# Order of the routing and of the first token group's outputs in a two-layer decoder with mixture of experts

## The diff under test

Seven things change together.

1. DVE takes the logits of group one ahead of the last add of the step before, chooses ahead of the fourth chunk's normalised rows, and computes both groups' positions ahead of most adds of the shared expert. TensorE's ranks of group one come ahead of the fourth chunk's transposes, into banks that the logits use (RANK).
2. ScalarE runs the silu of the shared expert's first chunk earlier, and the second group's exponential ahead of the third chunk's silu.
3. Ten scatters of the second group, not four, go ahead of the tiles, and the other six go behind tiles 1, 3, 5, 7, 9 and 11, not two behind every three tiles up to the seventeenth.
4. The gate weights (exponential, reciprocal, product) are computed ahead of the tiles.
5. The first group's outputs are loaded as soon as its last tile is stored, into y_first, which lies in the memory of xs.
6. DVE adds them into X (take_first), and takes the statistics and the first chunk's normalisation, beside tiles 30 to 46 (beside_tile).
7. Layer 1 starts with the first chunk normalised; DVE's loop takes experts and statistics only from the third chunk on and normalises from the second on, with retain ahead of take_experts.

```diff
@@ gpsimd
-                for m in range(4):
+                for m in range(10):
                     scatter(1, m)
                 for i in range(NTI):
...
-                    if i % 3 and i < 18:
-                        scatter(1, 4 + 2 * (i // 3) + i % 3 - 1)
+                    if i % 2 and i < 12:
+                        scatter(1, 10 + i // 2)
+                    if i == Y_TILE + 8:
+                        ln_pool(pool, s4, 0)
@@ tensor
                 route_in(2)
+                ranks(0)
                 turn_x(3)
                 route_out(2)
                 route_in(3)
+                route_out(3)
                 up(1)
-                route_out(3)
                 down(0)
-                ranks(0)
                 up(2)
                 down(1)
+                ranks(1)
                 up(3)
-                ranks(1)
                 down(2)
                 down(3)
@@ scalar
                 gate_exp(0)
+                silu(0)
                 turned_x(2)
                 routed(2)
                 turned_x(3)
-                silu(0)
                 routed(3)
                 silu(1)
+                gate_exp(1)
                 silu(2)
-                gate_exp(1)
                 silu(3)
                 act.wait_ge(s3["route"], TILE_STEP * NR_G)
+                act.activation(wgt[:, 1], wgt_gap[:], ACT.Exp, scale=0.5).then_inc(s3["gap_exp"], 1)
@@ vector
                 stats3(2)
+                logits_top(0)
                 scale_add(B - 1)
-                logits_top(0)
                 stats3(3)
                 ln_rows(dve, s3, 2, xr)
+                choose(0)
                 ln_rows(dve, s3, 3, xr)
-                choose(0)
-                add_shared(0)
                 positions(0)
                 logits_top(1)
-                add_shared(1)
                 choose(1)
+                add_shared(0)
                 positions(1)
-                add_shared(2)
-                add_shared(3)
+                for c in range(1, NCH):
+                    add_shared(c)
...
+                dve.wait_ge(s3["gap_exp"], 1)
+                dve.tensor_scalar(wgt[:, 0], wgt[:, 1], 1.0, None, ALU.add).then_inc(s3["wgt_ready"], 1)
...
+                def take_first(u):
+                    c, k, n = u // 8, u % 8 // TPC, u // 8 * TPC + u % TPC
+                    if u % 8 == 0:
+                        dve.wait_ge(s4[f"y_in{c}"], 16)
+                    if k:
+                        dve.wait_ge(s4["y_added"], u - TPC + 1)
+                    dve.scalar_tensor_tensor(X[:, n, :], y_first[:, n, ts(k, D)], wgt[:, k, n:n + 1], X[:, n, :], ALU.mult, ALU.add).then_inc(s4["y_added"], 1)
...
+                def beside_tile(u):
+                    if 0 <= u < 8:
+                        take_first(2 * u)
+                        take_first(2 * u + 1)
+                    if u in (8, 9, 14, 15):
+                        c = u // 12
+                        first_stats(c, u % 2 * 2)
+                        first_stats(c, u % 2 * 2 + 1)
+                    if u in (10, 16):
+                        first_means(u // 12)
+                    if u in (12, 13):
+                        first_apply(2 * u - 24)
+                        first_apply(2 * u - 23)
                 for i in range(NTI + 2):
                     if i < NTI:
                         blocks.append(tile_in(i))
                     if i >= 2:
                         tile_out(i - 2, blocks[i - 2])
+                    beside_tile(i - Y_TILE)
@@ sync
                 for i in range(NY):
+                    sp.wait_ge(s3[f"y_out{i}"], 16 * ((GTI - 1 - i) // NY + 1))
+                for c in range(2):
+                    sp.dma_start(y_first[:, ts(c, TPC)], ...).then_inc(s4[f"y_in{c}"], 16)
+                for i in range(NY):
                     sp.wait_ge(s3[f"y_out{i}"], 16 * ((NTI - 1 - i) // NY + 1))
-                for c in range(NCH):
+                for c in range(2, NCH):
                     sp.dma_start(y_tok[:, ts(c, TPC)], ...).then_inc(s4[f"y_in{c}"], 16)
@@ vector, layer 1
                 for k in range(NCH + 4):
-                    for lag, part in ((0, take_experts), (0, lambda c: ln_stats(dve, s4, c)), (1, retain), (2, inner_stats), (3, gate), (0, lambda c: ln_apply(dve, s4, c)),
-                                      (2, inner_apply), (4, add)):
-                        if 0 <= k - lag < NCH:
+                    for lag, part, begin in ((1, retain, 0), (0, take_experts, 2), (0, lambda c: ln_stats(dve, s4, c), 2), (2, inner_stats, 0), (3, gate, 0),
+                                             (0, lambda c: ln_apply(dve, s4, c), 1), (2, inner_apply, 0), (4, add, 0)):
+                        if begin <= k - lag < NCH:
                             part(k - lag)
```

More of the change, by code:

```diff
@@ L87, in prog @@
         TOK, NUM = (0, 1), (6, 5)
-        LOGIT, DOWN = (6, 5), (4, 6)
+        LOGIT, RANK, DOWN = (6, 5), (6, 5), (4, 6)
         V_STEP = 13
@@ L400, in prog @@
             "xT_ps", "xnT_ready", "r1_ps", "r1_ready", "ones_ready", "lg_ps", "route", "exp_ready", "up_ps", "hid_ready", "down_ps", "x_added", "prio_set",
-            "consts", "xs_set", "xs_stored", "w_in", "rank_ps", "row_end", "xs_ps", "xsT_ready", "t_up_ps", "t_hid", "t_down_ps", "y_ready",
+            "consts", "xs_set", "xs_stored", "w_in", "rank_ps", "row_end", "gap_exp", "wgt_ready", "xs_ps", "xsT_ready", "t_up_ps", "t_hid", "t_down_ps", "y_ready",
             *[f"xs_in{i}" for i in range(len(LOADS))])})
@@ L443, in prog @@
         loc = lambda n, sh, d=F32: stage.enter_context(nc.sbuf_tensor(n, sh, d))
+        Y_TILE = 30
+        y_first = xs[:].rearrange("p n d -> p (n d)")[:, 0:2 * TPC * 2 * D].rearrange("p (n d) -> p n d", d=2 * D)
+        sems.close()
+        s4 = ln_sems("s4")
+        s4.update({n: sem("s4_" + n) for n in (
+            "xT_ps", "xnT_ready", "proj_ps", "gate_ready", "lam_row_ready", "ret_ready", "y_ready", "yT_ps", "bn2_ready", "mv2_ready",
+            "ve2_ready", "rstd2_ready", "yn_ready", "ynT_ps", "zlin_ready", "z_ready", "o_ps", "x_added", "y_in0", "y_in1", "y_in2", "y_in3", "y_added")})
         with nc.Block() as block:
@@ L548, in _ @@
                 root(4)
+                for e in range(E):
+                    pool.memset(prio[:, e:e + 1], float(E - e)).then_inc(s3["prio_set"], 1)
+                pool.wait_ge(s3["prio_set"], E)
                 ln_pool(pool, s3, 1)
@@ L554, in _ @@
                 ln_pool(pool, s3, 3)
-                for e in range(E):
-                    pool.memset(prio[:, e:e + 1], float(E - e)).then_inc(s3["prio_set"], 1)
-                pool.wait_ge(s3["prio_set"], E)
                 xr_bits = xr.bitcast(I32)
@@ L794, in down @@
                         if c:
-                            pe.wait_ge(s3["route"], 2)
+                            pe.wait_ge(s3["route"], POS_STEP[0] - 3)
                     pe.wait_ge(s3["hid_ready"], IC * c + IC)
@@ L804, in ranks @@
                 def ranks(g):
-                    if g:
-                        pe.wait_ge(s3["route"], TILE_STEP * (g - 1) + 27)
-                    else:
+                    if g == 0:
                         pe.wait_ge(s3["consts"], 3)
-                        pe.wait_ge(s3["xnT_ready"], NCH)
                     pe.wait_ge(s3["route"], TILE_STEP * g + HOT_STEP)
                     flat = hot[:].rearrange("p n e -> p (n e)")
-                    pe.matmul(PS[:, 7, 0:NN * E], tri[:], flat, start=True, stop=True)
-                    pe.matmul(PS[:, 7, NN * E:2 * NN * E], ones_sq[:], flat, start=True, stop=True).then_inc(s3["rank_ps"], 1)
+                    pe.matmul(PS[:, RANK[g], 2 * P:2 * P + NN * E], tri[:], flat, start=True, stop=True)
+                    pe.matmul(PS[:, RANK[g], 3 * P:3 * P + NN * E], ones_sq[:], flat, start=True, stop=True).then_inc(s3["rank_ps"], 1)
                 turn_num(B - 2)
@@ L1238, in positions @@
                     dve.wait_ge(s3["rank_ps"], g + 1)
-                    got = PS[:, 7, 0:NN * E].rearrange("p (n e) -> p n e", e=E)
+                    got = PS[:, RANK[g], 2 * P:2 * P + NN * E].rearrange("p (n e) -> p n e", e=E)
                     row = lambda t: t[:].rearrange("p e n -> p (e n)")
@@ L1242, in positions @@
                     tiles = ts(g, GTI)
-                    step(dve.tensor_copy(tot[:], PS[:, 7, NN * E:2 * NN * E].rearrange("p (n e) -> p e n", e=E)))
+                    step(dve.tensor_copy(tot[:], PS[:, RANK[g], 3 * P:3 * P + NN * E].rearrange("p (n e) -> p e n", e=E)))
                     step(dve.tensor_tensor_scan(row(inc), row(keep), row(tot), 0.0, ALU.mult, ALU.add))
@@ L1290, in _ @@
                     t.then_inc(s2["v_ready"], 1)
+                dve.wait_ge(s3["gap_exp"], 1)
+                dve.tensor_scalar(wgt[:, 0], wgt[:, 1], 1.0, None, ALU.add).then_inc(s3["wgt_ready"], 1)
+                dve.wait_ge(s3["wgt_ready"], 1)
+                dve.reciprocal(wgt[:, 0], wgt[:, 0]).then_inc(s3["wgt_ready"], 1)
```

(46 more changed lines are left out.)

## What the kernel has to compute

```python
x = x + L0_attn(layernorm(x)); x = x + L0_xattn(layernorm(x), ctx)
# L0_ffn, xf = layernorm(x):
logits = relu(xf @ Wr1 + br1) @ Wr2 + br2
gates = softmax(logits); tg, ti = top_k(gates, 2); tg = softmax(tg / 2)
out = silu(xf @ Ws1 + bs1) @ Ws2 + bs2                 # shared expert, hidden 512
for e in range(8):
    h = silu(xf @ We1[e] + be1[e]) @ We2[e] + be2[e]   # expert, hidden 512
    out = out + sum(tg * (ti == e))[:, None] * h
x = x + out
# L1_attn, x normalised again:
q, v = x @ Wq.T, x @ Wv.T; state = scan(v, lam)
y = layernorm(q * state) * silu(x @ Wg.T); x = x + y @ Wo.T
x = x + L1_xattn(...); x = x + L1_ffn(...)
```

## Where the time went without the edit

| what | value |
|---|---|
| median of 3 runs | 761.66 us (758.89 to 763.28) |
| the profiled execution's own time | 762.29 us |
| its span, first to last instruction | 760.5 us |
| busy: PE / DVE / ACT / POOL | 501.5 / 473.2 / 287.9 / 265.3 us |
| mean granted TensorE clock | 0.803 |
| scatters of rows (L568) | 32, 984 ns each |
| scatters of tile outputs (L595) | 46, 958 ns each |
| start of the first tile's transpose | 305.84 us |
| start of tile 24's transpose (second group) | 357.71 us |
| start of the last output's scatter | 409.19 us |

### One profiled run, no edit

How to read it: one execution, slowest core, us unless ns; L and a number is a source line. 1 busy time by engine, 2 the same in 40 slices (tenths; PEclk the granted TensorE clock), 3 DMA queues, 4 the chain that set the end, 5 groups by cost and what they waited for, 6 DMA issues and landing times. The chain is left out here.

```text
span 760.5 us, 11248 instructions
## 1 busy us (share of the span) xinstructions
PE 501.5 (66%) x3597; PEld 350.7 (46%) x3597; DVE 473.2 (62%) x1134; ACT 287.9 (38%) x572; POOL 265.3 (35%) x319
## 2 busy tenths in 40 slices
PE   2299687788287797896994575347868788590006
PEld 2165576664154466896994234112433333240006
DVE  1283799884377636342443878477768772576984
ACT  1124200001584441453553101114657477167544
POOL 1510244453166417475453213632223201007700
PEclk9555999899597999898997767556999899695558
DMA  6590000000343301314113400222222200000001
GB/s 159 126 138 1 1 0 0 0 0 2 102 142 92 111 11 52 114 54 119 34 33 117 74 0 0 81 67 77 66 80 67 74 3 4 0 1 0 0 0 55
DMA packets 47119, 39.14 MB, mean 51 GB/s; under 512 B 5894, under 2 KB 41930, under 8 KB 47066
## 3 DMA queue, kind: packets, MB, share of 16 engines
q1 hardware_dynamic: 44058, 33.14, 16.2%
q0 software_dynamic: 3008, 5.34, 2.2%
HBM read 24.68 MB, written 12.53 MB: 49 GB/s over the span
## 5 line engine op out<-in xcount | busy, mean ns | idle before, releaser
L1932 DVE TENSOR_REDUCE neg_max<-PS 128x4 f32<-128x1024 f32 x64 | 76.5, 1222 | 27.1 <-PE PS L1600 26.3
L1789 ACT ACTIVATE pt<-PS 128x1024 f32<-128x1024 f32 x64 | 65.5, 1024 | 47.8 <-PE PS L1625 47.6
L1026 ACT ACTIVATE hid<-PS,b1T 128x128 f32<-128x128 f32 x184 | 52.4, 368 | 67.2 <-PE PS L869 66.3
L488 POOL TENSOR_TENSOR qs<-state,qT 128x1024 f32<-128x1024 f32 x16 | 38.0, 2388 | 89.0 <-DVE state L1108 72.3
L595 POOL DMA_INDIRECT y_dram<-hid,xs x46 | 44.1, 958 | 44.0 <-DVE hid L1311 39.5
L1108 DVE TENSOR_TENSOR_SCAN state<-rhoT,upd 128x256 f32<-128x256 f32 x64 | 54.8, 916 | 1.2
L869 PE MATMUL PS<-hid 128*128 128x128 f32 x368 | 52.4, 288 | 0.3
L674 PE MATMUL PS<-wo_rep,qs 128*128 128x128 f32 x256 | 38.0, 319 | 19.2 <-POOL qs L488 19.2
L877 PE MATMUL PS<-w2a,hid 128*128 x368 | 49.9, 280 | 0.6 <-ACT hid L1026 0.6
L869 PEld LDWEIGHTS PS<-hid 128*128 128x128 f32 x368 | 47.7, 203 | 0.8 <-DVE hid L1302 0.7
L674 PEld LDWEIGHTS PS<-wo_rep,qs 128*128 128x128 f32 x256 | 36.6, 232 | 22.3 <-issue 22.3
(11 more groups left out here) (341 smaller groups left out, 1186.6 us busy)
## 6 DMA issues: line engine op xcount, KB each, us to landing
max_bc<-max_dram SPq DMA_DIRECT2D x8, 512.0 KB, 4.0
xs_dram<-pad_rows SPq DMA_DIRECT2D x4, 774.0 KB, 13.4
parts_dram<-qk_parts SPq DMA_DIRECT2D x8, 384.0 KB, 3.2
w2a<-in_L_ffn_We SPq DMA_DIRECT2D x8, 256.0 KB, 5.5
w1a<-in_L_ffn_We SPq DMA_DIRECT2D x1, 2048.0 KB, 9.1
y_tok<-y_dram SPq DMA_DIRECT2D x4, 512.0 KB, 5.5
xs<-xs_dram SPq DMA_DIRECT2D x2, 774.0 KB, 7.3
q_st<-parts_dram SPq DMA_DIRECT2D x16, 96.0 KB
```

The costliest lines, as they stand in the source:

```text
L488: pool.tensor_tensor(qs[g][:], state[g][:], qT[:, ds(b * T, T)].unsqueeze(1).broadcast_to([P, HALF, T]), ALU.mult).then_inc(s1[f"qs{g}"], 1)
L1026: act.activation(hid2[i % 2][:, k, :], PS[:, i % 2, ts(k, P)], ACT.Silu, bias=b1T[:, ds(now + k, 1)]).then_inc(s3["t_hid"], 1)
L1789: act.activation(pt[n % NPB][:], PS[:, 4:6, :].rearrange("p h (n t) -> p h n t", t=T), ACT.Exp).then_inc(s5["exp_ready"], 1)
L1932: dve.tensor_reduce(neg_max[:, :, :, g].rearrange("p n h -> p h n"), PS[:, ts(f % 2, HG), :].rearrange("p h (n t) -> p h n t", t=T), axis= ...
```

## Measured

New time over old: 0.9695, so faster.

| | before | after |
|---|---|---|
| median of 4 runs | 760.27 us (757.09 to 763.28) | 736.6 us (733.96 to 741.03) |
| ratio after to before, 95% interval | | 0.9695 [0.9631, 0.976] |
| the profiled execution's own time, span | 762.29, 760.5 us | 736.02, 734.3 us |
| mean granted TensorE clock | 0.803 | 0.816 |

The account below looks back on a forecast made before the run. The prediction took three stretches, before, within and after the expert tiles, each bound by something else: 761.7 - 6 (ahead) - 9 (border) + 4.5 (work beside tiles) - 12 (behind) = 739 us, between 728 and 750.

Parts of the forecast that it names:

- Ahead of the tiles: Before the first expert tile: scatters about 15 us earlier remove TensorE's 5.75 us load wait and some slow matmuls; gain 6 us.
- 1 us for the gate weights: Ahead of the tiles: the added weight arithmetic costs about 1 us, already taken off the 6 us gain there.
- The border: Between the two groups: earlier scatters remove TensorE's 7.13 us wait for rows and about 2 us slow restart; gain 9 us.
- The work beside the last 16 tiles: Last 16 tiles: DVE has some 0.25 us spare for about 0.6 us extra work; 0.3 us a tile, 4.5 us cost.
- the row of 0.56 us: In a 1.9 us tile: DVE's 0.56 us ahead of the weight copy, claimed to be a register load, not free time.
- Behind the tiles: After the last tile: the 3.88 us load and two chunks' sums, statistics and normalisation leave DVE's path; gain 12 us.
- one wait of 3 us for the second chunk's projection: Behind the tiles: the second chunk's projection becomes a new wait of about 3 us, within the 12 us term.

## Review

### Why the prediction was right in its time, and wrong in two of its terms and part of a third

The forecast was 739 us, from 761.7 - 6 - 9 + 4.5 - 12; measured were 736.6 us, where the kernel before took 760.27. The main cause is that waits went from the path that sets the end, in three places, while the engines do the same work: about 8 us ahead of the first expert tile, 9 us at the border between the two token groups, and 7 to 8 us behind the last tile. Two terms were wrong in opposite directions, by 4.1 and 4.6 us, and cancelled, which was luck.

- **Ahead of the tiles, forecast 6 us: near in size, half right in its mechanism.** The first tile's eviction moved from 312.10 to 304.32 us, 7.8 us. The scatters started 14 us earlier (15 forecast), and most of that could not be used, since TensorE was still at the shared layer and the value projection until 296. The forecast took the gain to be TensorE's wait of 5.75 us for the first rows and left the shared layer's time as it was. The wait went, but a new one of 2.97 us, for DVE behind its adds and the gate weights, came in its place, so that the stretch from the start of the value projection to the first eviction got only 3.6 us shorter. The other 4.2 us came from the shared layer, which ended sooner: TensorE no longer waited there 2.20 us for ScalarE's silu and 1.49 us for DVE's choice, and eight matmuls behind the first of these waits took 3.70 us in place of 5.40. With the old order alone put back, the kernel took 748.1 us, and the three waits returned (2.20, 1.48 and 5.73 us). The forecast charged 1 us for the gate weights; what it did not see either is that their exponential also moved a table load of ScalarE (1.28 us) behind the first tile's matmuls, where it delays the first silu.
- **The border, forecast 9 us: right.** The three intervals between evictions around it took 15.25 us before and 5.97 after, so 9.3 us less. With only the old pacing of the scatters put back, TensorE's wait of 7.13 us returned and the kernel took 749.7 us. This wait costs more than its length, because the matmuls behind it ran at nearly half the speed: eight took 1.92 us and later ones 1.06.
- **The work beside the last 16 tiles, forecast as a cost of 4.5 us: this step failed.** The step was that the 0.56 us of idle time ahead of DVE's weight copy is a register load and so not free. Measured were 0.4 us in all (29.31 against 28.87 us for the last 15 intervals). The two sums of a tile took 0.60 us, and in six of the eight tiles with sums the copy then followed at once; in the other two TensorE's matmuls, not a register, ended an idle time of 0.16 and 0.46 us. Already the row of 0.56 us from which the forecast argued names TensorE's matmuls as what ended it. In other tiles the profile names nothing, and there the register load, which stands ahead of the copy in the code, may be the cause. Either way the gap was free for an engine instruction placed in it. Moved behind the last tile, the same work cost 7.9 us of the trace and the kernel took 745.6 us.
- **Behind the tiles, forecast 12 us: this step failed too, the term was too large.** The stretch from the last eviction to the end of the retention's part fell by 7.4 us, from 65.67 to 58.25. The forecast charged one wait of 3 us for the second chunk's projection, and one of 3.48 us came, though the profile names nothing that ended it. What the forecast left out is the third and fourth chunk. The change also sets the scan of a chunk ahead of the sums of the next, and DVE works in program order, so the sums wait with it: 12.6 us passed from the third chunk's sums to the fourth's where before the change it was 9.9. With the scan put back behind the sums, and nothing else, the stretch took 52.09 us, 13.6 us less than before the change, and the kernel 730.2 us. Of the 6.2 us between the two orders (58.25 against 52.09) not all are the order's: up to the turning of the third chunk it was worth about 2.8 us and TensorE's clock about 1.3.

That DVE's instructions keep their order is what the Trainium skill states in "PSUM — Partial Sum Buffer", section "Engine vs sequencer instructions": the queues of ScalarE, VectorE and GpSimd are strict FIFO. The trace agrees: the sums of the third chunk began at 404.73 us, behind the scan, though the load of their inputs was issued at 395.25; with the scan put back behind them they began as soon as that load had landed, 3.97 us after its issue (396.17 to 400.14).

What stays open: each part put back alone cost 9.0 to 13.1 us by the medians (748.1, 749.7 and 745.6 against 736.6), 33.5 us together, more than the 23.7 us gained. The traces give about 7 to 9, 8.5 and 7.7 us for them, 23 to 25.5 together. Unchanged stretches differed by 1 to 2.5 us between profiles (behind the retention 283.7 us in two of them, 285.1 to 285.7 in three and 286.2 before the change), and the kernel after was not timed beside these runs. Whether the excess is scatter of that kind or the parts hold each other up was not tried, nor was the new pacing of the scatters alone in the kernel before.

### What to carry to other kernels

Read what ends each wait on the path and price the stages one by one: here the same instructions, issued at other places, were worth 3%. Where a pipeline leaves an engine a gap, even one that the profile ascribes to issue or to a register load, a short instruction may fit into it for nothing, as long as another engine sets the period; compare the period of tiles with and without it. After moving work off a path, look again at the order of what is left: an instruction that waits for another engine, set ahead of one that is ready, took back some 6 us of the 13.6 to be had, at least 2.8 of them by the order itself. And a wait that goes can leave room for the next one: here 5.75 us for a load became 2.97 us for another engine.

### What the runs showed of the hardware

DVE's idle time ahead of an instruction that follows a register load in the code (0.47 to 0.59 us in most tiles, with no releaser named) is time that other DVE work covers: with 0.60 us of sums in front it was not listed in six of eight tiles. That the register load causes it is read from the code; no run took the load away.

At the border TensorE's clock held at its upper level once the wait was gone. The table by stretches of before has 0.94 from 307 to 358 us and 0.84 from 358 to 372, behind the wait at the border (full speed, 1.00, is 2.4 GHz; the parts below it are spent at 1.2):

```profile
307.00:358.00 51.00, 43.87 (x368) 43.43 (x368) 20.32 (x66) 25.08 (x88) 32.25 (x35) 0.94 0.27 82
358.00:372.00 14.00, 13.86 (x105) 13.62 (x105) 5.01 (x16) 6.48 (x24) 4.78 (x5) 0.84 0.21 60
```

The same table of after, for the first group's tiles and the border (columns: stretch, length, busy time and instructions of PE, PEld, DVE, ACT and POOL, granted clock, DMA share, GB/s), has 1.00 in both:

```profile
299.00:348.00 49.00, 47.00 (x408) 46.25 (x409) 21.92 (x72) 28.53 (x97) 28.00 (x31) 1.00 0.25 73
348.00:360.00 12.00, 11.87 (x106) 11.60 (x105) 6.19 (x20) 6.84 (x24) 5.82 (x7) 1.00 0.37 122
```

At the border this is so in each of the four kernels without that wait. At the first tiles it is not: with the same order ahead of the tiles, the kernel with the sums behind the tiles had 0.93 (300.5 to 350 us) and the one with the scan put back 0.97 (299.5 to 349), and the first tile's eight matmuls took 1.42 and 1.65 us there against 1.16. So some of what the order ahead of the tiles gave in the profile of after is a clock that other runs of that order did not have.

The table load of ScalarE took 1.28 us wherever the traces show one. The Trainium skill, in "ScalarE: Activation LUTs", section "What ACT_TABLE_LOAD costs", states about 1283 ns for the load alone, and the trace agrees.
